# A lag of three steps for the value matmuls, with four probability buffers and one set of query rows

## The edit

The value matmuls run three steps behind the scores instead of two, and the masks stay two steps behind. There are four probability buffers instead of three. The query rows of a block (`qst`, 8 KB of each partition) have one buffer instead of two, so the next block's rows are written two steps later. The parts of the normalisation run one step later. As both buffers have 8 KB, everything behind the query rows keeps its place; the list of what GpSimd waits for before it overwrites each place with expert weights is changed to match.

```diff
-LAG = 2
+LAG = 3
+MASK_LAG = 2
+P_BUFS = LAG + 1
...
-            at_step(_first[2] + 1 + _k, _what, _j + 1)
-        _when = (*(_first[NG] + 4 + k for k in range(NORM_PARTS)), ...
+            at_step(_first[2] + 3 + _k, _what, _j + 1)
+        _when = (*(_first[NG] + 5 + k for k in range(NORM_PARTS)), ...
...
-Q_OP_AT = PROBS_AT + 3 * G * QB * 4
+Q_OP_AT = PROBS_AT + P_BUFS * G * QB * 4
 QST_AT = Q_OP_AT + 2 * G * QB * 2
-Q_AT = QST_AT + 2 * TB * H * ROWS * 2
+Q_AT = QST_AT + TB * H * ROWS * 2
...
+def masks_at(n):
+
+    if n < N_STEPS:
+        return range(max(n - MASK_LAG, 0), n - MASK_LAG + 1)
+    return range(N_STEPS - MASK_LAG, N_STEPS) if n == N_STEPS else ()
...
-        probs = place("probs", [P, 3, G, QB], F32, PROBS_AT)
+        probs = place("probs", [P, P_BUFS, G, QB], F32, PROBS_AT)
-        qst = place("qst", [P, 2, TB, H, ROWS], BF16, QST_AT)
+        qst = place("qst", [P, TB, H, ROWS], BF16, QST_AT)
...
             free = {0: (misc_read, MISC_USE["expert_weights", W_GROUPS - 1]),
                     1: (q_ready, NB),
                     2: (misc_filled, MISC_USE["q_operand", len(UNITS) - 1]),
-                    4: (ring_filled, SLOT[N_STEPS]),
-                    5: (pv_done, N_STEPS)}
+                    3: (ring_filled, SLOT[N_STEPS]),
+                    4: (pv_done, N_STEPS)}
...
-                    if n >= 3:
-                        act.wait_ge(pv_done, n - 2)
+                    if n >= P_BUFS:
+                        act.wait_ge(pv_done, n - P_BUFS + 1)
...
-                for done in values_at(n):
+                for done in masks_at(n):
                     if done in MASK_COUNT:
```

More of the change, by code:

```diff
@@ L126 @@
         for _k, _what in enumerate(("q_high", "q_mid", "q_low", "q_guard")):
-            at_step(_first[2] + 1 + _k, _what, _j + 1)
-        _when = (*(_first[NG] + 4 + k for k in range(NORM_PARTS)), _first[NG + 1] + 3, _first[NG + 1] + 4, _first[NG + 1] + 5,
+            at_step(_first[2] + 3 + _k, _what, _j + 1)
+        _when = (*(_first[NG] + 5 + k for k in range(NORM_PARTS)), _first[NG + 1] + 3, _first[NG + 1] + 4, _first[NG + 1] + 5,
                  _first[NG + 2] + 3, _first[NG + 2] + 4, _first[NG + 3] + 2, _first[NG + 3] + 3, _first[NG + 3] + 5, _first[NG + 3] + 7)
@@ L395, in _ @@
             nc.gpsimd.iota(iota_e[:], pattern=[[1, E]], base=0, channel_multiplier=0).then_inc(consts_ready, 1)
-            nc.gpsimd.memset(qst[:].rearrange("p b i h r -> p (b i h) r")[:, :, GUARD + 3:ROWS], 0.0).then_inc(zeros_ready, 1)
+            nc.gpsimd.memset(qst[:].rearrange("p i h r -> p (i h) r")[:, :, GUARD + 3:ROWS], 0.0).then_inc(zeros_ready, 1)
             for b in range(NB):
@@ L501, in _ @@
                         if PACKED[n]:
-                            to = probs[:, n % 3, :, c0:QB].rearrange("p (c r) n -> p c r n", r=2)
+                            to = probs[:, n % P_BUFS, :, c0:QB].rearrange("p (c r) n -> p c r n", r=2)
                             of = ring4[:, s % 3, :, 0:QB - c0].rearrange("p (r c) n -> p c r n", r=2)
@@ L505, in _ @@
                             half = s - SLOT[n]
-                            to, of = probs[:, n % 3, 2 * half:2 * half + 2, c0:QB], ring[:, s % 3, :, c0:QB]
+                            to, of = probs[:, n % P_BUFS, 2 * half:2 * half + 2, c0:QB], ring[:, s % 3, :, c0:QB]
                         nc.scalar.activation(to, of, ACT.Exp).then_inc(ring_drained, 1)
@@ L620, in q_views @@
                 return (by_head(q_sb[:, TB * j:TB * j + TB, :]), by_head(left),
-                        qst[:, j % 2].rearrange("p i h r -> p (i h) r"))
+                        qst[:].rearrange("p i h r -> p (i h) r"))
             def q_high(j):
@@ L646, in q_guard @@
                         step(nc.vector.tensor_tensor(shift[:, tiles], shift[:, tiles], shiftb[:, r], ALU.subtract))
-                nc.vector.tensor_copy(qst[:, j % 2].rearrange("p i h r -> p (i h) r")[:, :, GUARD:GUARD + 3],
+                nc.vector.tensor_copy(qst[:].rearrange("p i h r -> p (i h) r")[:, :, GUARD:GUARD + 3],
                                       shiftb[:].rearrange("p c i h -> p (i h) c")).then_inc(done, 1)
@@ L864, in _ @@
                         dve.wait_ge(ring_drained, SLOT[done + 1])
-                        p_cols = probs[:, done % 3, :, c0:c1]
+                        p_cols = probs[:, done % P_BUFS, :, c0:c1]
                         nc.vector.tensor_tensor(p_cols, p_cols,
@@ L980, in side @@
                             ins = turn(misc_bf[:, TB * c + i, :],
-                                       qst[:, j % 2, i, h:h + 2, :].rearrange("p h r -> p (h r)"), identb[:])
+                                       qst[:, i, h:h + 2, :].rearrange("p h r -> p (h r)"), identb[:])
                     ins.then_inc(misc_filled, 1)
@@ L1070, in values @@
                     ins = nc.tensor.matmul(pv[32 * k:32 * k + 32, c0:QB], v_op[:, kt, col:col + 32],
-                                           probs[:, n % 3, k, c0:QB], start=(kt == 0), stop=(kt == KEY_TILES[j] - 1),
+                                           probs[:, n % P_BUFS, k, c0:QB], start=(kt == 0), stop=(kt == KEY_TILES[j] - 1),
                                            tile_position=(0, 32 * k))
```

## The program it belongs to

```python
x = L0_attn_hidden_states                       # (1, 2048, 128)
# attention on _layernorm(x)
q = (h @ Wq + bq) * scale;  k = h @ Wk;  v = h @ Wv + bv
scores = jnp.einsum('bqhd,bkhd->bhqk', q, k)
scores = jnp.where((chunk[None, :] <= chunk[:, None]) | (pos[None, :] <= pos[:, None] + 50), scores, neg)
out = jnp.einsum('bhqk,bkhd->bqhd', softmax(scores), v)
x = x + out @ Wo + bo
# experts on _layernorm(x)
probs = softmax(logits);  topk_probs, topk_idx = top_k(probs, 2)
h = gelu(x @ w1[e] + b1[e]);  y = h @ w2[e] + b2[e]
x = x + sum over the two experts of y * topk_probs
```

## Where the time went without the edit

| | |
|---|---|
| median of three runs | 544.75 us |
| profiled execution, its own time | 546.19 us |
| span in the profile | 544.4 us |
| TensorE (PE) busy | 488.4 us, 90% |
| ScalarE (ACT) busy | 447.4 us, 82% |
| VectorE (DVE) busy | 318.7 us, 59% |
| GpSimd (POOL) busy | 55.1 us, 10% |

### Its profile

The page is one execution under the profiler, slowest core; times in us unless marked ns, Lnnn a source line. Parts: engine busy times, 40 slices in busy tenths (PEclk is TensorE's granted clock), DMA queues, the critical chain, the costliest instruction groups (busy, mean ns, idle before and its releaser), DMA issues.

```text
span 544.4 us, 8942 instructions
## 1 busy us (share of the span) xinstructions
PE 488.4 (90%) x3410; PEld 253.7 (47%) x3410; DVE 318.7 (59%) x702; ACT 447.4 (82%) x554; POOL 55.1 (10%) x56
## 2 busy tenths in 40 slices
PE   1966879789999998989999999999999899999995
PEld 1865222222313232221213212467788788888884
DVE  6796583775635555323423032389976776666665
ACT  1468779789898898999999999985788778787873
POOL 4110000210000006000003200491000000000000
PEclk9997799999999999999999999998999999999999
DMA  6501011000000100000000300011112111111210
GB/s 191 174 20 61 2 20 20 7 8 10 10 11 11 58 12 1 13 10 3 8 4 8 61 6 7 0 30 39 45 54 59 39 52 44 63 57 41 68 48 19
DMA packets 17740, 18.98 MB, mean 35 GB/s; under 512 B 2256, under 2 KB 11392, under 8 KB 17568
## 3 DMA queue, kind: packets, MB, share of 16 engines
q1 hardware_dynamic: 17696, 18.39, 12.3%
HBM read 15.17 MB, written 1.11 MB: 30 GB/s over the span
## 4 chain that ended last, share of the span: by engine, by line
PE 43%; ACT 22%; issue 9%; DVE 6%; POOL 3%; SPq 1%; DMA 0%; ACTq 0%; DVEq 0%
ACT probs L507 19%; PE pv L1108 14%; PE ring L1091 13%; PE pv L1070 8%; PE ring L1053 4%; POOL w_parts L435 2%; DVE probs L866 2%; PE misc L897 2%; ACT h_sb L519 1%; POOL w_parts L433 1%; ACT h_hi L524 1%; SPq L357 1%; PE misc L1008 1%; PE misc L987 1%; PE misc L997 1%
## 5 line engine op out<-in xcount | busy, mean ns | idle before, releaser
L507 ACT ACTIVATE probs<-ring 128x1024 f32<-128x1024 f32 (+10 forms) x316 | 270.3, 1011 | 24.9 <-PE ring L1053 24.3
L1070 PE MATMUL pv<-probs,v_op 128*32 128x512 f32 (+11 forms) x1376 | 160.2, 538 | 9.5 <-DVE probs L866 9.1
L1053 PE MATMUL ring<-q_op,k_op 64*128 64x512 bf16 (+11 forms) x688 | 107.3, 350 | 14.6 <-ACT probs L507 7.1
L519 ACT ACTIVATE h_sb<-ring,b1T 128x512 f32<-128x512 f32 x128 | 80.9, 684 | 36.1 <-PE ring L1091 30.7
L891 DVE TENSOR_TENSOR h_lo<-h_sb,h_hi 128x1024 fp32r<-128x1024 f32 x64 | 80.0, 1257 | 38.5 <-ACT h_hi L524 38.5
L866 DVE TENSOR_TENSOR probs<-probs,mask 128x400 f32<-128x400 f32 (+11 forms) x76 | 48.2, 659 | 86.5 <-ACT probs L507 86.2
L1053 PEld LDWEIGHTS ring<-q_op,k_op 64*128 64x128 bf16 x688 | 27.2, 93 | 144.5 <-ACT probs L507 122.6
L1091 PE MATMUL ring<-x_parts,w_parts 128*128 128x512 f32 x384 | 92.6, 390 | 0.0
L1108 PE MATMUL pv<-h_hi,w_parts 128*128 128x512 f32 x248 | 84.9, 404 | 4.6 <-issue 3.1
L1091 PEld LDWEIGHTS ring<-x_parts,w_parts 128*128 128x128 f32 x384 | 71.9, 188 | 15.9 <-issue 1.0
L524 ACT CAST h_hi<-h_sb 128x1024 fp32r<-128x1024 f32 x64 | 67.2, 1050 | 2.0
(11 more groups left out here) (128 smaller groups left out, 332.9 us busy)
## 6 DMA issues: line engine op xcount, KB each, us to landing
gb<-gates_dram SPq DMA_DIRECT2D x32, 256.0 KB, 3.1
raw<-in_L_ffn_w_dram SPq DMA_DIRECT2D x16, 256.0 KB, 2.9
sums<-o_sb SPq DMA_DIRECT2D x128, 16.0 KB
x_sb<-_attn_hidden_states_dram SPq DMA_DIRECT2D x4, 256.0 KB, 4.2
limrow<-limit_dram SPq DMA_DIRECT2D x1, 1024.0 KB, 9.7
out_dram<-x_sb SPq DMA_DIRECT2D x4, 256.0 KB, 2.4
wqkv<-in_L_attn_Wq_dram SPq DMA_DIRECT2D x1, 64.0 KB, 3.7
wqkv<-in_L_attn_Wk_dram SPq DMA_DIRECT2D x1, 64.0 KB, 3.4
```

Of the source, the lines that this page charges most:

```text
L507: nc.scalar.activation(to, of, ACT.Exp).then_inc(ring_drained, 1)
L519: ins = nc.scalar.activation(h_sb[:, m % 2, f, :], ring[:, s % 3, k, :], ACT.Gelu_apprx_tanh, bias=b1T[:, FT * (m % E) + f:FT * (m % E) + ...
L1053: ins = nc.tensor.matmul(to, k_op[rows, 2 * g + c, P * kt:P * kt + P], q_op[rows, u % 2, c, c0:QB], start=True, stop=True, tile_position=( ...
L1070: ins = nc.tensor.matmul(pv[32 * k:32 * k + 32, c0:QB], v_op[:, kt, col:col + 32], probs[:, n % 3, k, c0:QB], start=(kt == 0), stop=(kt == ...
```

## On the chip

The edit cost 1.5% of the run time.

The changed kernel took 552.89 us (551.47 to 556.45, four runs) against 545.04 us before on the same chip: a ratio of 1.0152, 95% interval 1.0103 to 1.0202. The forecast was 540.2 us.

The account below looks back on a forecast made before the run. The prediction took TensorE and ScalarE to share the limit in the attention stage, with slack only up to about 240 us. It summed 544.75 - 6 (mask waits) + 1.5 (expert stage start) = 540.2 us, range 536.0 to 545.0.

Parts of the forecast that it names:

- The mask waits go: In the attention stage, nearly all 7.7 us (12 times) that TensorE's value matmuls waited for VectorE masks should go.
- About 6 us of them reach the end: In the attention stage, about three quarters of the mask waits removed reach ScalarE and the end: 6 us less.
- No instruction is added or removed, and the one price is at the expert stage: Instructions stay the same; the only price is GpSimd's later split of the fourth expert's weights, charged 1.5 us.
- The later query rows: One set of query rows instead of two was taken to shift the layout, delaying the fourth expert's weight split.
- 1.5 us at the start of the expert stage: The later weight split mostly crowds VectorE while the expert stage starts, where TensorE idles 1.77 us: 1.5 us charged.
- The group of 4.58 us: A slow TensorE group as the expert stage starts, after 1.77 us idle, in the kernel before.
- the fifth weight split: After the last scores GpSimd splits five experts' weights instead of four, at 4.9 us each.
- The strongest way to the other side: Expert group at 368.57 us waits for GpSimd, adding 4.9 us; only 2 us of mask waits gained: 547.7 us; slower 0.16.

## Review

### Why the prediction was wrong

The main cause of the slowdown is a place that the prediction did not look at. The kernel works through 16 units, four for each of four blocks of queries (blocks 0 to 3, units 0 to 15). The copy of a finished unit out of the only PSUM tile for the value sums is hung on the step `LAST_STEP + LAG`. With the lag at three it fell into the step in which VectorE routes the block before, and VectorE took it last. TensorE's next unit can't write that tile before the copy is done. The collision happens in the last unit of blocks 1, 2 and 3. Put into the old kernel alone, by moving only the routing into the copy's step, it made that kernel 5.4 us slower (549.95 against 544.54 us). Taken out of the changed kernel, with the copy ahead of the routing and the gates' transpose a step later, it gave 5.4 us back (547.52 against 552.89 us). The whole loss was 7.85 us. For the rest there are traces, but no run that takes it out: without this collision the kernel was still 0.44% slower than the old one, where the forecast was 4.5 us faster.

Point by point:

- **The mask waits go.** Right. In the attention stage TensorE waited 9.1 us for masks before and 1.2 us after.
- **About 6 us of them reach the end.** As far as the traces show, about right. Between the four places where it lost time (the last unit of each block) the changed kernel gained 2.9, 1.2, 2.0 and 0.3 us on the old one, 6.3 us together, read from the starts of the units' first exponentials. With the copy ahead of the routing it was 6.4 us. These are differences of single traces, and the gain was not tied to the mask waits one by one. It did not last: with the query rows written earlier too, it was 2.9 us, and the whole stage, from the first exponential to the last, was 1.8 us shorter than in the old kernel.
- **No instruction is added or removed, and the one price is at the expert stage.** This step failed. The prediction priced what the lag was to free and where the weights are split, but did not ask what else is counted from the lag or moved. Two such things cost 11.2 us together in the trace, which the sum put at nothing. The copy behind the routing cost 2.9, 2.6 and 1.2 us in units 7, 11 and 15, the last of blocks 1, 2 and 3; the other is the next point.
- **The later query rows** were in the diff and got no term of their own: the prediction took the single set of rows only as a shift of the layout. In the last unit of block 0, whose units have just five steps, TensorE waited 2.77 us for the last piece of the rows of block 1, and the changed kernel lost 4.6 us there. Removing that wait as well, the copy still first, cut the loss there to 0.3 us, but the stage ended only 0.9 us earlier. VectorE now wrote the rows ahead of masks and of the copy into `xnT` (input of the routing), and TensorE waited 3.4 us for masks instead of 1.2, and twice 0.86 us for `xnT`. The times of the two kernels overlap (547.08 to 548.19 and 545.59 to 549.21 us), so what the wait is worth by itself in whole time stays open.
- **1.5 us at the start of the expert stage.** Near the size that the two traces give: 5.6 of the 6.8 us by which the span grew were lost before the end of the last exponential, 1.2 after. But the old kernel's trace is no firm base for it. From the end of the last exponential to the end of the span it took 196.0 us, and 194.9 us with only its routing moved; the changed kernel and its five variants took 197.1 to 198.3 us. So the price is 1.1 to 3.4 us by these traces. The group of 4.58 us that the prediction took as simply slow ran while the granted clock was 0.87 (370 to 380 us); in the old kernel with only the routing moved the clock was 1.00 there, and the same group took 2.97 us. Part of the price is plain in the records: three value groups instead of two lie behind the first expert's matmuls, and the time from the last exponential to the last value matmul rose from 3.8 to 4.6 us. The rest was not separated from the fifth weight split, and no run tested that split alone.
- **The strongest way to the other side** was a start of the expert stage held by the weight split, at 547.7 us. The time did end on that side, beyond it, but by another way.

The sum as the traces have it, in us of the profiled spans: 0.78 of a later start, 6.34 gained, 11.21 lost at four places, 1.15 at the end: 0.78 - 6.34 + 11.21 + 1.15 = 6.80, which is 551.2 - 544.4.

Two of the three waits for the copy cost more than their length. In the changed kernel TensorE stood for 1.47 us in each of units 7, 11 and 15. In unit 15 the granted clock stayed at 1.00, and the loss was 1.2 us. In units 7 and 11 it fell to the lower of its two levels, 1.2 GHz of 2.4, for a while (0.91 on average from 130 to 150 us and again from 220 to 240 us), and the losses were 2.9 and 2.6 us; behind the wait in unit 7 a value group took 1.93 us instead of 1.06. The Trainium skill, "TensorE: Matmul & The Clock Gate", section "What's actually happening", says that the gate is set by how busy the engine has been recently; the trace agrees, as the fall came behind these waits, and with the copy first the granted clock was 1.00 in both stretches.

That the copy could not overtake the routing is the order of VectorE's queue: its copy started at 138.41 us, behind the last routing instruction (138.19 us, 0.18 us long), though the tile it reads had been complete since 136.05 us. The Trainium skill, "PSUM — Partial Sum Buffer", section "Engine vs sequencer instructions", says that the queues of ScalarE, VectorE and GpSimd are strictly first in, first out; the trace agrees.

What stays open: even with the copy ahead of the routing and the query rows early, the kernel is slower than the old one (546.98 us, ratio 1.0045, 1.0025 to 1.0064). In the one trace of it the attention stage is 1.8 us shorter, the start 0.2 us later and the rest 1.2 us longer. That would be a gain of 0.4 us on the old kernel's trace, but that trace is of an execution of 546.19 us, above all the other runs of the old kernel (543.31 to 545.78 us). Half of the ten runs of the kernel with both edits took 547.87 to 549.21 us, at a lower mean granted clock than the other half, and none of these was profiled.

### What to carry to other kernels

When a pipeline's lag is a constant, list everything whose place is computed from it, not only the stage that is meant to move: here the release of a single PSUM tile moved by one step, behind a side job of 1.9 us, and cost 5.4 us. In an in-order queue, put the short instruction that another engine waits for ahead of side work in the same step. When a step is moved to end a wait, look at once for what takes its place: two of the edits here only exchanged one wait for another, of up to 1.6 and 2.1 us.

### What the runs showed of the hardware

Behind a stop of TensorE of only 1.47 us the granted clock fell to its lower level in two of three places of the changed kernel (0.91 on average over 20 us), and stayed at 1.00 in the third. The cost of the stop was 2.9 and 2.6 us where the clock fell, and 1.2 us where it did not. The same three stops put into the old kernel (1.47 to 1.48 us) again brought it down in two places (0.91), but not in the same two, at a cost of 2.5 us each, and cost 0.9 us in the third. Three stops of 1.57 us, in the changed kernel with the routing one step later, left it at 1.00. So the length of a stop alone did not decide whether the clock fell.
